# Second part of a two-layer kernel: values by one wide product, block transposition and placing on ScalarE

**Trace summary.** The page is one execution under the profiler, slowest core; times in us unless marked ns, Lnnn a source line. Parts: engine busy times, 40 slices in busy tenths (PEclk is TensorE's granted clock), DMA queues, the critical chain, the costliest instruction groups (busy, mean ns, idle before and its releaser), DMA issues. The chain is left out here.

```text
span 1843.6 us, 51382 instructions
## 1 busy us (share of the span) xinstructions
PE 1689.9 (92%) x16578; PEld 1420.5 (77%) x16594; DVE 1440.9 (78%) x4986; ACT 1150.2 (62%) x3347; POOL 941.0 (51%) x1255
## 2 busy tenths in 40 slices
PE   5899999999999999999999984699999999999997
PEld 4677777777777777777777773588888888888886
DVE  5787778878778787787787863789888888888884
ACT  3677677777777777777777772355554455555552
POOL 3666666666666666666666661323333333433322
PEclk9999999999999999999999997799999999999998
DMA  5222223223223223232232220000010000000000
GB/s 180 72 70 74 73 73 77 74 69 82 70 74 78 73 76 76 68 82 69 74 79 73 72 55 29 13 2 19 24 31 19 19 19 19 19 19 18 19 17 20
DMA packets 104696, 100.00 MB, mean 54 GB/s; under 512 B 20706, under 2 KB 70755, under 8 KB 104291
## 3 DMA queue, kind: packets, MB, share of 16 engines
q1 hardware_dynamic: 103680, 96.79, 20.5%
q10 hardware_dynamic: 866, 1.26, 0.2%
HBM read 22.47 MB, written 8.39 MB: 17 GB/s over the span
## 5 line engine op out<-in xcount | busy, mean ns | idle before, releaser
L294 POOL TENSOR_TENSOR qk<-turned_ab,swapped_b 128x512 f32<-128x512 f32 x256 | 326.9, 1277 | 391.4 <-DMA swapped_b<-turned_ab 338.7
L370 ACT ACTIVATE probs<-scores,neg_max 128x256 f32<-128x256 f32 (+1 forms) x1024 | 424.1, 436 | 81.4 <-DVE neg_max L488 81.3
L488 DVE CUSTOM_DVE_ANT_0 scores<-scores,mask_sb 128x256 f32<-128x256 f32 (+1 forms) x1024 | 329.4, 394 | 160.1 <-PE scores L630 157.1
L477 DVE SCALAR_TENSOR_TENSOR turned_ab<-qk_p,bqk_sb,turn_sb 128x512 f32<-128x512 f32 x512 | 359.7, 744 | 55.5 <-PE qk_p L593 43.4
L357 ACT ACTIVATE probs_T<-turned_p 128x768 f32<-128x768 f32 x256 | 212.5, 830 | 184.2 <-PE turned_p L641 182.8
L593 PE MATMUL qk_p<-x_hl,w_hl 128*128 128x256 f32 x1536 | 254.6, 302 | 38.2 <-DVE turned_ab L477 31.4
L593 PEld LDWEIGHTS qk_p<-x_hl,w_hl 128*128 128x128 f32 x1536 | 201.7, 192 | 89.2 <-DVE turned_ab L477 62.5
L1204 PEld LDWEIGHTS down<-w_sb,mid 128*128 128x128 f32 x2048 | 248.1, 192 | 10.3
L968 ACT ACTIVATE mid<-up 128x512 f32<-128x512 f32 x256 | 149.4, 606 | 168.1 <-PE up L1195 162.9
L1204 PE MATMUL down<-w_sb,mid 128*128 128x128 f32 x2048 | 250.0, 275 | 0.0
L641 PE MATMUL turned_p<-ident,probs 128*128 128x128 f32 x1536 | 216.6, 277 | 32.1 <-POOL probs L304 25.1
(11 more groups left out here) (114 smaller groups left out, 2694.3 us busy)
## 6 DMA issues: line engine op xcount, KB each, us to landing
swapped_b<-turned_ab SPq DMA_DIRECT2D x1024, 64.0 KB, 2.0
x_in<-in_x SPq DMA_DIRECT2D x32, 128.0 KB, 2.1
x_res<-in_x SPq DMA_DIRECT2D x32, 128.0 KB, 2.3
x<-x_new SPq DMA_DIRECT2D x32, 128.0 KB, 1.9
xb<-x SPq DMA_DIRECT2D x16, 256.0 KB, 3.3
xr<-x SPq DMA_DIRECT2D x16, 256.0 KB, 3.1
out<-fin SPq DMA_DIRECT2D x64, 64.0 KB, 1.8
w_sb<-in_w SPq DMA_DIRECT2D x2, 1024.0 KB, 8.9
```

Source lines behind the costliest of these rows:

```text
L294: pool.tensor_tensor(qk[row.parity][:, side, 2 * j:2 * j + 2, :], turned_ab[n % 4][:, 0, :, :], swapped_b[n % 4][:, :, :], ALU.add).then_i ...
L370: last = act.activation(probs[u % 4][:, h, at:at + keys], scores[u % 2][:, h, at:at + keys], ACT.Exp, scale=-1.0, bias=neg_max[u % 4][:, t ...
L477: last = dve.scalar_tensor_tensor(out=turned_ab[n % 4][:, :, c, :], in0=part, scalar=bqk_sb[:, col:col + 1], in1=turn_sb[:, side, :, :], o ...
L488: last = dve.tensor_tensor_reduce(s, s, mask_sb[:, COLS - keys:COLS], -1.0, 3.0e38, ALU.add, ALU.min, neg_max[u % 4][:, t, h:h + 1])
```

**Timings so far.**

| | us |
|---|---|
| time, median of 3 (lowest to highest) | 1845.5 (1841.54 to 1847.04) |
| the profiled execution: its own time | 1845.42 |
| its span | 1843.6 |
| busy over the span: PE, DVE, ACT, POOL | 1689.9, 1440.9, 1150.2, 941.0 |
| 400 us in the second part (1300 to 1700): PE, DVE, ACT, POOL busy | 377.8, 338.3, 205.7, 142.8 |
| granted TensorE clock in those 400 us | 1.00 |

**Reference program.**

```python
x = L0_attn_x                                         # [32, 256, 128]
x = x + _layernorm(_L0_attn_ref(_layernorm(x), ...))  # 16 heads of 64, causal over 256; the first part
x = x + _layernorm(_L0_ffn_ref(_layernorm(x), ...))   # the second part, below

def _L0_ffn_ref(x, ...):                      # s = 32, b = 256, h = 128
    hn = layernorm(x, ln1_w, ln1_b)
    qkv = hn @ in_proj_w.T + in_proj_b
    q, k, v = jnp.split(qkv, 3, axis=-1)      # each to [s, b, 16 heads, 8]
    scores = jnp.einsum('sbnd,tbnd->bnst', q, k) / np.sqrt(8)
    scores = jnp.where(causal, scores, -jnp.inf)
    probs = softmax(scores)
    attn = jnp.einsum('bnst,tbnd->sbnd', probs, v).reshape(s, b, h)
    x1 = x + attn @ out_proj_w.T + out_proj_b
    hn2 = layernorm(x1, ln2_w, ln2_b)
    rp = softmax(hn2 @ router_w.T)            # 8 experts, the best 2 are kept
    gates = rp where among the best 2, else 0
    hmid = gelu(einsum('th,ehf->tef', hn2, w1))
    return x1 + einsum('tef,efh->th', hmid * gates[:, :, None], w2)
```

**Change tried.** The values of a chunk are formed by one product with 512 columns instead of 64 small ones, which had made them already turned and four times over. VectorE transposes the result in blocks of 32x32, and four copies on ScalarE, at k == 4, put each head's eight features at their place in `v_x`, whose other elements are zero from the start; the mask is gone. The value columns of the weight are permuted on the host. Beside that: the scores are made in two halves with the transposes of `z2` between them, the last `second` of chunk t stands behind `first` of expert 0, the exponential is in two halves, VectorE's order at k == 0 and 1 is another, the last spread of the keys stands before the Gelus of expert 7, and `z1` is normalised before `y0`.

```diff
+            pool.memset(v_x[:, :, :], 0.0)
-        USES = [(f"s{j}", 0, s_less, 4, j + 1) for j in range(4)]
-        USES += [("t2", -1, hn2_copied, 1, 1), ("logits", -1, route, 11, 2)]
-        USES += [(f"v{j}", 0, v_spread, 4, j + 1) for j in range(4)]
+        USES = [("s0", 0, s_less, 4, 1), ("s1", 0, s_less, 4, 2), ("t2", -1, hn2_copied, 1, 1),
+                ("s2", 0, s_less, 4, 3), ("s3", 0, s_less, 4, 4), ("logits", -1, route, 11, 2), ("v", 0, v_turned, 1, 1)]
...
ScalarE:
+            def place_values(i, heads):
+                act.wait_ge(v_turned, i.count(1, 1))
+                wait(act, o_ready, i.count(1, 0))
+                for n in heads:
+                    of = slice(32 * n, 32 * n + 32)
+                    act.activation(v_x[of, :, :].rearrange("p c (g n f) -> p n (c g) f", g=4, n=4)[:, n, :, :],
+                                   v_T[of, :].rearrange("p (a f) -> p a f", f=HD2), ACT.Copy).then_inc(v_spread, 1)
...
-                        act.wait_ge(s_less, i.count(4, 4))
-                        act.activation(p_exp[:, :, :, :], s_sub[:, :, :, :], ACT.Exp, scale=HD2 ** -0.5).then_inc(p_ready, 1)
+                        for half in range(2):
+                            of = slice(half * CC // 2, (half + 1) * CC // 2)
+                            act.wait_ge(s_less, i.count(4, 2 * half + 2))
+                            act.activation(p_exp[:, of, :, :], s_sub[:, of, :, :], ACT.Exp, scale=HD2 ** -0.5).then_inc(p_ready, 1)
+                    if k == 7 and nxt.exists():
+                        spread(nxt, 1, (3,))
                     if m.exists():
                         gelu(m, k)
+                    if k == 4 and i.exists():
+                        place_values(i, range(4))
...
VectorE:
+                        if m.exists():
+                            router_math(m, 0)
                         if t.exists():
                             gate(t, 7)
-                        if m.exists():
-                            router_math(m, 0)
...
+                    if k == 1 and m.exists():
+                        router_math(m, 1)
+                        gate(m, 0)
...                     (reciprocal and product of the probabilities stand behind these now)
-                        normalise(xb[nxt.parity], mv1, root1[:, 1, :], y0[nxt.parity])
                         normalise(xb[nxt.parity], mv1, root1[:, 6, :], z1).then_inc(ln1, 1)
+                        normalise(xb[nxt.parity], mv1, root1[:, 1, :], y0[nxt.parity]).then_inc(ln1, 1)
-                    if k == 3 and i.exists():
-                        wait(dve, o_ready, i.count(1, 0))
-                        for j in range(4):
-                            dve.wait_ge(v2_ready, i.count(4, j + 1))
-                            dve.tensor_tensor(v_x[:, 4 * j:4 * j + 4, :], bank[BANK[f"v{j}"]][:, :].rearrange("p (c f) -> p c f", c=4),
-                                              vm_sb[:, :].unsqueeze(1).to_broadcast([128, 4, D]), ALU.mult).then_inc(v_spread, 1)
                     if k == 2 and i.exists():
+                        dve.wait_ge(v2_ready, i.count(1, 1))
+                        wait(dve, v_spread, i.count(4, 0))
+                        dve.transpose(v_T[:, :], bank[BANK["v"]][:, :]).then_inc(v_turned, 1)
...
TensorE:
+                            score(i, (0, 1))
                         if m.exists():
                             transposes("t2", z2, lambda: pe.wait_ge(ln2, m.count(4, 4)), t2_ready, m, i)
-                        if t.exists():
-                            second(t, 7)
+                        if i.exists():
+                            score(i, (2, 3))
...
                     if m.exists():
                         first(m, k)
+                    if k == 0 and t.exists():
+                        second(t, 7)
                     if k == 0 and i.exists():
-                        for j in range(4):
-                            wait_bank(pe, f"v{j}", i)
-                            for n in range(4):
-                                tokens = ROWS * (4 * j + n)
-                                for g in range(4):
-                                    last = pe.matmul(bank[BANK[f"v{j}"]][32 * g:32 * g + 32, n * D:(n + 1) * D],
-                                                     hnT[:, tokens:tokens + ROWS], win_sb[:, 2 * D:3 * D],
-                                                     start=True, stop=True)
-                            last.then_inc(v2_ready, 1)
+                        wait_bank(pe, "v", i)
+                        pe.matmul(bank[BANK["v"]][:, :], win_sb[:, 2 * D:3 * D], hnT[:, :], start=True, stop=True).then_inc(v2_ready, 1)
```

More of the change, by code:

```diff
@@ L721, in __init__ @@
         self.hm_sb = sb("hm_sb", [128, 2, 4])
-        self.vm_sb = sb("vm_sb", [128, D])
         self.m32_f = sb("m32_f", [128, 16, ROWS])
@@ L730, in load @@
                          (self.bin_sb[:, :], n["b_in2"]), (self.ln_sb[:, :], n["ln_cols"]), (self.win_sb[:, :], n["w_in2"]),
-                         (self.vm_sb[:, :], n["value_mask"]), (self.bo2_sb[:, :], n["b_out2"]), (self.wo2_sb[:, :], n["w_out2"]),
+                         (self.bo2_sb[:, :], n["b_out2"]), (self.wo2_sb[:, :], n["w_out2"]),
                          (self.router_sb[:, :], n["router"]), (self.tri_sb[:, :, :], n["tri"]), (self.w1_sb[:, :, :], n["w1"]),
@@ L736, in wait_loaded @@
     def wait_loaded(self, engine):
-        engine.wait_ge(self.loaded, 16 * 13)
+        engine.wait_ge(self.loaded, 16 * 12)
 def second_part(nc, x1, out, weights):
@@ L754, in second_part @@
         router_sb, w1_sb, w2_sb, id_sb = weights.router_sb, weights.w1_sb, weights.w2_sb, weights.id_sb
-        hm_sb, vm_sb, m32_f, tri_sb = weights.hm_sb, weights.vm_sb, weights.m32_f, weights.tri_sb
+        hm_sb, m32_f, tri_sb = weights.hm_sb, weights.m32_f, weights.tri_sb
         w1_hl = sb("w1_hl", [D, 2, EXPERTS, FF], F32R)
@@ L774, in second_part @@
         k_x = sb("k_x", [D, CC, 4, ROWS])
+        v_T = sb("v_T", [128, TOK])
         v_x = sb("v_x", [128, CC, D])
@@ L823, in second_part @@
         v2_ready = sem("v2_ready")
+        v_turned = sem("v_turned")
         v_spread = sem("v_spread")
@@ L892, in step @@
                 if nxt.exists():
-                    wait(sp, ln1, (nxt + -2).count(3, 3))
+                    wait(sp, ln1, (nxt + -2).count(4, 4))
                     sp.dma_start(xb[nxt.parity][:, :, :], x1_chunks[nxt.number()]).then_inc(xb_loaded[nxt.parity], 16)
@@ L933, in step @@
                 if nxt.exists():
-                    pool.wait_ge(ln1, nxt.count(3, 2))
+                    pool.wait_ge(ln1, nxt.count(4, 2))
                     root(mv1[:, :, 1], root1, ln1_root, nxt, 7)
@@ L945, in step @@
                     pool.tensor_tensor(root1[:, 6, :], root1[:, 5, :], root1[:, 1, :], ALU.mult).then_inc(ln1_root, 1)
-                    pool.wait_ge(ln1, nxt.count(3, 3))
+                    pool.wait_ge(ln1, nxt.count(4, 4))
                     pool.tensor_tensor(y0[nxt.parity][:, :, :], y0[nxt.parity][:, :, :],
@@ L994, in step @@
                     if k == 0 and i.exists():
-                        act.wait_ge(s_less, i.count(4, 4))
                         wait(act, p_step, i.count(4, 0))
-                        act.activation(p_exp[:, :, :, :], s_sub[:, :, :, :], ACT.Exp, scale=HD2 ** -0.5).then_inc(p_ready, 1)
+                        for half in range(2):
[4 more added lines that the diff above has]
+                        spread(nxt, 1, (3,))
                     if m.exists():
                         gelu(m, k)
+                    if k == 4 and i.exists():
+                        place_values(i, range(4))
                     if k == 5 and nxt.exists():
                         act.wait_ge(t1_ready, nxt.count(1, 1))
-                        wait(act, v2_ready, nxt.count(4, 0))
+                        wait(act, v2_ready, nxt.count(1, 0))
                         act.activation(hnT[:, :], bank[BANK["t1"]][:, :], ACT.Identity, bias=ln_sb[:, 1:2],
                                        scale=ln_sb[:, 0:1]).then_inc(hn_copied, 1)
-                    if k >= 5 and nxt.exists():
-                        for side, heads in {5: ((0, (0, 1, 2)),), 6: ((0, (3,)), (1, (0, 1, 2))), 7: ((1, (3,)),)}[k]:
+                    if k in (5, 6) and nxt.exists():
+                        for side, heads in {5: ((0, (0, 1, 2)),), 6: ((0, (3,)), (1, (0, 1, 2)))}[k]:
                             spread(nxt, side, heads)
@@ L1088, in less_maxima @@
             def less_maxima(i):
-                wait(dve, p_ready, i.count(1, 0))
+                wait(dve, p_ready, i.count(2, 0))
                 for j in range(4):
@@ L1105, in step @@
                             less_maxima(i)
+                        if m.exists():
+                            router_math(m, 0)
                         if t.exists():
                             gate(t, 7)
-                        if m.exists():
-                            router_math(m, 0)
```

(38 more changed lines are left out.)

**Predicted.** TensorE, 94% busy in a steady chunk of 42.4 us, was taken as the bound. About 1.1 of its 2.65 us, plus 0.1 to 0.2 us, gave 1.2 us times 16, 19 us: about 1826 us, range 1806 to 1839 us.

**Outcome.** Change in run time: -2.3%.

The kernel after the change takes 1802.5 us (1801.04 to 1806.35) against 1845.86 us before, each the median of four executions: the ratio is 0.9774, with a 95% interval of 0.9758 to 0.9791.

A forecast was written before the change was run, and what follows sets the result against it.

The forecast's parts named there:

- The step that failed: Second part, steady chunk of 42.4 us: TensorE, 94% busy, sets the end, its chain running through matmuls nearly without a break.
- the ceiling: Second part, sixteen chunks: TensorE gives up 2.65 us a chunk, 42 us in all, if nothing else ends last.
- The limit by the gates: At expert 4: gate 2 ends some 2.2 us later against 3.2 us of slack, leaving about 1.1 of TensorE's 2.65 us.
- the halves and the reordered scores: In each chunk: reordered scores and the halved exponential may add 0.1 to 0.2 us of gain.
- The term of the product: TensorE, values of each chunk: 64 products of 3.63 us become one wide product of 0.98 us, 2.65 us less.
- the transposition: VectorE, each chunk: one block transposition of a 128x512 tile, about 0.6 us, replaces four multiplications of 2.5 us.
- The placings: ScalarE, before a pair of Gelus: four placings at about 0.78 us, some 3.1 us, should just fit where it idles.
- the way by which the kernel might have become slower: Placings over 0.78 us delay Gelus and copy by over 1 us; with late gates, about 1852 us; slower by over 0.3%: 0.05.

**Why the prediction was wrong.**

**The main cause.** More than half of the gain came from something that the forecast had no term for: TensorE's part of the loop over the chunks became short enough to stay loaded. Ten of the sixteen chunks run in a loop, two steps (chunks) to a turn. With that loop merely written out, and all work as before the change, the kernel took 1818.5 us against 1841.6 us on the chip of that run, so 23 us of the old time were TensorE standing still for its own instructions. The same edit on the kernel after brought nothing (1800.3 us there, where the kernel after would take 1799.9 us by the measured ratio). The change took 252 matmuls and weight loads out of each step, and with them the 36 blocks of instructions that had been fetched in 300 us of the loop; after it there were none. The remaining 18.2 us, between the two kernels with their loops written out, are the shorter product less new waits.

**The step that failed** is the first: that TensorE, 94% busy in the 42.4 us of a step, sets the end with a chain that "runs through its matmuls nearly without a break", so that only their work was left to shorten. With the loop written out a step of the same work takes 39.74 us. The other 2.6 us stood in the trace of the kernel before: idle time ahead of the queries' or the heads' products (1.0 to 1.7 us in each step) and, at each jump back, of the scores, put down to "issue" and not to a semaphore. The forecast had no term for them. From that followed the ceiling, "42 us in all", that only the product's 2.65 us in each of sixteen steps were at stake. That the measured gain, 43 us, comes so near to this ceiling is chance: the product gave about 1 us of its 2.65 us in a step, and the standstills gave the rest.

**The limit by the gates held.** The forecast said that 1.1 us of the 2.65 us remain in each step, as gate 2 comes later and expert 4's products wait for it. In the kernels with their loops written out a step fell from 39.74 to 38.76 us, so by 1.0 us. After the change gate 2 ends 0.06 us before expert 4's products begin, where it had 3.2 us. The forecast's reason for it shows too: VectorE stands idle for 1.46 us before the last gate of the chunk before (1.6 us forecast), and from there to the end of gate 2 it is busy for 15.95 of 16.34 us. What the forecast didn't name is a second limit of nearly the same size. With the wide product alone in the kernel before, and the gates in their old order, TensorE waited 1.66 us for the first Gelu of expert 0, and a step took 38.9 us. After the whole change, in the second turn of the loop, that wait is 0.45 us, and the gates make the other two, of up to 0.3 and 0.4 us. Whether the halves of the exponential or the moved products of the last expert shortened it, no run tells; the 0.1 to 0.2 us that the forecast gave the halves and the reordered scores weren't measured alone.

**The term of the product** was sized well (2.65 us forecast; 3.63 us became 1.02 us), and so was the transposition (0.6 us forecast, 0.71 us measured).

**The placings** on ScalarE took 0.63 us each, not 0.78 us. The Gelu behind them starts as they end, about 0.5 us after it could have, and no product on TensorE waits for it: the way by which the kernel might have become slower didn't open.

**Which part did it.** The wide product alone in the kernel before, with the values left in the wrong places, took 1804.2 us, which is 37 of about 42 us on that chip, with no block fetched in 300 us of its loop either. The transposition, the placing and the new order make the values usable and bring about 4 us more, which is hardly clear of the noise. That the gaps hang on the number of instructions, and not on the shorter product, is borne out by 64 small, superfluous products put into the kernel after: the steps without a jump or a gap stayed at 38.6 us, so their work cost nothing there, but the 36 blocks came back, and with them a gap of 1.8 to 1.9 us at each jump; the kernel took 1815.9 us. The gap in the later part of the step, which had been 1.0 to 1.7 us before the change, came back in three of the loop's ten steps only, and why isn't settled. So the number of instructions alone gave back about 16 us, not the whole 23 us.

**What to carry to other kernels.**

Idle time that no semaphore explains, on the engine that sets the end and at the same place of each turn of a loop, is worth a count of its own: lay it beside the packets of the instruction queue in the same stretch, and beside a step of the same work outside the loop. If such gaps are there, a change that removes many small instructions gains more than their busy time, and one that adds them to a loop that just stays loaded loses more. Writing the loop out tells with one run how much of the time such gaps hold; done to the changed kernel as well, it shows what the change is worth without them.

**What the runs showed of the hardware.**

- TensorE kept a loop of about 1,480 matmuls and weight loads loaded (no block in 300 us) and fetched one of about 1,990 anew in each turn (36 blocks in 300 us). With the register, semaphore and branch instructions that the traces record beside them, a turn has about 1,550 and 2,060 instructions. The two kernels with loops written out differ by 4,032 instructions and by 16 blocks of 16,384 bytes (81 against 65), about 65 bytes each; so by this estimate the loops are about 101 and 134 kB long. Where between them the limit lies wasn't tried. The Trainium skill, "Runtime: NRT & Kernel Launch", section "Instruction fetch mechanics", gives TensorE 128 KiB or 2048 instructions, which agrees with 1,550 that stayed loaded and 2,060 that didn't, and says that a taken branch to a page outside the current two stalls for a fetch. The stall agrees with the idle time of 1.6 to 2.2 us at the jump back; the two pages don't, since the six blocks of the shorter loop were jumped back over from 1380 to 1680 us with not one fetched.
- Fetching seldom cost time in a straight run: 30 blocks came in 300 us (1380 to 1680) of the old kernel with its loop written out, with TensorE busy all the 300 us. It wasn't always free: outside these 300 us that kernel has one standstill of 0.93 us in the middle chunks, and the new kernel written out has two, of 0.8 and 1.1 us.
- The loop that didn't stay loaded fetched about ten blocks a turn, where its two steps written out took eight.
